# Reordered turns, waits and residuals, and the outputs' sums on GpSimd, in a gated recurrence

### What does this kernel compute?

```python
x = x + attention(x, cond)        # 16 heads, 2 keys each, then W_proj + b_proj
# recurrence over t, with xz, xr, xh = x @ W_z, x @ W_r, x @ W
def step(h, xs):
    z = sigmoid(xzt + h @ U_z + vz)      # vz = cond @ C_z + b_z, and so on
    r = sigmoid(xrt + h @ U_r + vr)
    hh = tanh(xht + r * h @ U + vh)
    h_new = (1.0 - z) * h + z * hh
    return (h_new, h_new)
x = x + states
```

### Which lines change?

Seven things are changed. The early turns use banks 0, 1, 4 (or 5) and 6 (or 7) in place of 0 and 1 alone, and the products of the offset come behind them. One warm-up product stands behind each half of the key and value products, and one more behind both (three in place of two). The condition's products for C and Z come before the first half of the attention, and VectorE's residuals are put behind them. One attention block moves from step 1 to step 2, and a turn from step 2 to step 1. In the first step of a group, the wait for x_lo stands before piece 8 of R in place of before piece 3. The wait for the r gate's read of its bank is taken per half, before each piece. And the output's sum is two operations on GpSimd, a scaling and an addition, in place of one on VectorE; VectorE's next write of the same h buffer waits for the scaling.

```diff
-        ATTEND_AT = dict(zip((1, 3, 4, 5, 7, 8, 9, 11), [(1, g) for g in range(G)]))
+        ATTEND_AT = dict(zip((2, 3, 4, 5, 7, 8, 9, 11), [(1, g) for g in range(G)]))
-        TURN_AT = {2: (2, 0), 6: (2, 1), 10: (2, 2), 13: (3, 0), 17: (3, 1), 21: (3, 2), 25: (3, 3)}
+        TURN_AT = {1: (2, 0), 6: (2, 1), 10: (2, 2), 13: (3, 0), 17: (3, 1), 21: (3, 2), 25: (3, 3)}
...
                 if o % 2:
                     i.then_inc(kv_made, 1)
-            warm(2, 7)
+                    warm(1, 7)
+            warm(1, 7)
...
+            def turns_early(s, act_bank, dve_bank):
+                pe.wait_ge(x_in[s], 16)
+                pe.wait_ge(xT_act, s)
+                turn(s, 0, 0)
+                pe.wait_ge(xT_dve, s)
+                turn(s, 1, 1)
+                pe.wait_ge(dq_act, s + 1)
+                turn(s, 2, act_bank)
+                pe.wait_ge(dq_dve, s + 1)
+                turn(s, 3, dve_bank)
+
             pe.wait_ge(dkv_ready, 2)
-            pe.wait_ge(x_in[0], 16)
-            turn(0, 0, 0)
-            turn(0, 1, 1)
-            (products of the offset into bank 3)
-            pe.wait_ge(xT_act, 1)
-            turn(0, 2, 0)
-            pe.wait_ge(xT_dve, 1)
-            turn(0, 3, 1)
+            turns_early(0, 4, 6)
...
             pe.wait_ge(blk_ready, 4)
-            pe.wait_ge(s_ready, 3)
+            pe.wait_ge(wp_in, 16)
+            pe.wait_ge(s_ready, 1)
             n_products(0, 2)
             n_products(1, 3)
-            (the four turns of slice 1 in banks 0 and 1)
+            turns_early(1, 5, 7)
+            pe.wait_ge(n_act, 1)
+            (products of the offset into bank 2)
...
-            attend_early(0)
             pe.wait_ge(cond_w_in, 16 * 3)
             for g in (C, Z):
                 v_products(g, OUT_BANK)
+            attend_early(0)
             attend_early(1)
...
-            def project(g, which, grp):
+            def project(g, which, grp, read=None, count=0):
                 for m, k, n in PIECES[which]:
+                    if read:
+                        pe.wait_ge(read[m], count)
...
-            BEHIND = [((R, 3, 9),), ...
+            BEHIND = [((R, 3, 8), (R, 8, 9)), ...
-            BEHIND_OUT = [((R, 3, 10),), ...
+            BEHIND_OUT = [((R, 3, 8), (R, 8, 10)), ...
...
+                        if g == R and a == 8 and v == 0:
+                            pe.wait_ge(x_lo_ready, KC * (grp + 1) + 1)
+                        if g == R and t:
+                            i = project(g, slice(a, b), grp + 1, r_ready, t)
+                        else:
+                            i = project(g, slice(a, b), grp + 1)
...
                     if v == 0 and more:
                         pe.wait_ge(x_hi_ready, KC * (grp + 1) + 1)
-                        pe.wait_ge(r_ready[KC - 1], t)
...
                     pe.wait_ge(x_hi_ready, KC * (grp + 2))
-                    if grp:
-                        pe.wait_ge(x_lo_ready, KC * (grp + 1) + 1)
...
-            for m in range(KC):
-                residual_early(0, m, 0, TS)
             dve.wait_ge(v_made, 2)
             condition(0, C, OUT_BANK)
             condition(1, Z, OUT_BANK)
             rest_of_u(0, R)
             for m in range(KC):
+                residual_early(0, m, 0, TS)
+            for m in range(KC):
                 residual_early(1, m, 0, GS)
             for k in range(KC):
                 rest_of_x1(0, k)
+            condition(2, R, IN_BANK)
             for m in range(KC):
                 residual_early(1, m, GS, TS)
-            condition(2, R, IN_BANK)
...
+                if t > 1:
+                    dve.wait_ge(h_less_ready, t - 1)
                 in_parts(now, zc, keep[:], ALU.subtract, zc_ready, t + 1,
                          hs_ready, t + 2, h16, h16_ready, t + 1)
-                nc.vector.scalar_tensor_tensor(
-                    out=y, in0=now, scalar=1 / H_SCALE, in1=xT[:, :, t, :],
-                    op0=ALU.mult, op1=ALU.add).then_inc(y_ready, 1)
+                residual(t, 1)
                 if rounds:
                     rest_of_x1(grp + 1, 1)
                 if t == 1:
                     rest_of_x1(1, 1)
-                residual(t, 1)
+
+        @block.gpsimd
+        def _(pool):
+            for t in range(LAST):
+                pool.wait_ge(h16_ready[1][KC - 1], t + 1)
+                if t:
+                    pool.wait_ge(y_ready, t)
+                nc.gpsimd.tensor_scalar(h_less[:], hs[:, t % 2], 1 / H_SCALE, None, ALU.mult).then_inc(h_less_ready, 1)
+                pool.wait_ge(h_less_ready, t + 1)
+                nc.gpsimd.tensor_tensor(y_of(t // 2)[:, :, :, t % 2], h_less[:], xT[:, :, t, :], ALU.add
+                                        ).then_inc(y_ready, 1)
```

More of the change, by code:

```diff
@@ L108, in build @@
         zc = sb("zc", [P, KC, B])
+        h_less = sb("h_less", [P, KC, B])
         x_less = sb("x_less", [P, KC, B])
@@ L171, in build @@
         h16_ready = [[sem(f"h16_{n}_ready{k}") for k in range(KC)] for n in range(2)]
+        h_less_ready = sem("h_less_ready")
         x_less_ready = sem("x_less_ready")
@@ L174, in build @@
         yT_ready = sem("yT_ready")
+        y_last_ready = sem("y_last_ready")
         o_dve = sem("o_dve")
@@ L307, in turn @@
                 i.then_inc(turned, 1)
-            pe.wait_ge(dkv_ready, 2)
-            pe.wait_ge(x_in[0], 16)
-            turn(0, 0, 0)
-            turn(0, 1, 1)
[L314 to L319, removed]
-            pe.wait_ge(xT_act, 1)
-            turn(0, 2, 0)
-            pe.wait_ge(xT_dve, 1)
-            turn(0, 3, 1)
+            def turns_early(s, act_bank, dve_bank):
[8 more added lines that the diff above has]
+                turn(s, 3, dve_bank)
+            pe.wait_ge(dkv_ready, 2)
+            turns_early(0, 4, 6)
             def n_products(n, bank):
@@ L333, in _ @@
             pe.wait_ge(blk_ready, 4)
-            pe.wait_ge(s_ready, 3)
+            pe.wait_ge(wp_in, 16)
+            pe.wait_ge(s_ready, 1)
             n_products(0, 2)
             n_products(1, 3)
[L338 to L344, removed]
+            turns_early(1, 5, 7)
+            pe.wait_ge(n_act, 1)
+            for j in range(2):
+                for jj in range(2):
+                    i = mm(ps[:, 2, j:j + 1], wp[:, jj, j * P:(j + 1) * P], bias[:, NV + jj:NV + jj + 1],
+                           start=(jj == 0), stop=(jj == 1))
+            i.then_inc(x_off_made, 1)
             pe.wait_ge(consts_ready, 5)
-            pe.wait_ge(dq_act, 2)
-            pe.wait_ge(dq_dve, 2)
             pe.wait_ge(xT_act, 4)
@@ L384, in _ @@
             scores_early(3)
-            pe.wait_ge(n_act, 1)
+            pe.wait_ge(s_ready, 3)
             n_products(2, 2)
@@ L502, in _ @@
             BEFORE = [((R, 0, 3),), ((C, 0, 2),), (), ((C, 7, 9),)]
-            BEHIND = [((R, 3, 9),), ((R, 9, 12), (Z, 0, 3), (C, 2, 4)), ((Z, 3, 6), (C, 4, 7)), ((Z, 6, 12), (C, 9, 12))]
+            BEHIND = [((R, 3, 8), (R, 8, 9)), ((R, 9, 12), (Z, 0, 3), (C, 2, 4)), ((Z, 3, 6), (C, 4, 7)), ((Z, 6, 12), (C, 9, 12))]
             BEFORE_OUT = [((R, 0, 3),), ((C, 0, 5),), ((C, 5, 10),), ((C, 10, 12),)]
-            BEHIND_OUT = [((R, 3, 10),), ((R, 10, 12), (Z, 0, 2)), ((Z, 2, 6),), ((Z, 6, 12),)]
+            BEHIND_OUT = [((R, 3, 8), (R, 8, 10)), ((R, 10, 12), (Z, 0, 2)), ((Z, 2, 6),), ((Z, 6, 12),)]
             BEFORE_1 = [(), (), ((C, 0, 2),), ((C, 2, 5),)]
@@ L523, in pieces @@
                             pe.wait_ge(z_ready, t + 1)
-                        i = project(g, slice(a, b), grp + 1)
+                        if g == R and a == 8 and v == 0:
[4 more added lines that the diff above has]
+                            i = project(g, slice(a, b), grp + 1)
                     return i
@@ L592, in _ @@
                 pe.wait_ge(o_ready, T // 4 - 1 + k)
-                pe.wait_ge(y_ready, T + k)
+                pe.wait_ge(y_ready, LAST)
+                pe.wait_ge(y_last_ready, k + 1)
                 nc.tensor.transpose(ps[:, k, 0:P], y_of(T // 2 - 1)[:, k].rearrange("p b t -> p (b t)"), ident
@@ L619, in _ @@
             turned_back_in(0, 0, 0)
-            turned_back_in(0, 2, 0)
+            turned_back_in(0, 2, 4)
             n_copy(0, 2)
             turned_back_in(1, 0, 0)
-            turned_back_in(1, 2, 0)
+            turned_back_in(1, 2, 5)
             act.wait_ge(s_ready, 2)
@@ L773, in _, with turned_in @@
             nc.vector.tensor_reduce(s_off[:], s_all[:], mybir.AxisListType.X, ALU.add).then_inc(s_ready, 1)
-            def turned_in(s, q):
+            def turned_in(s, q, bank):
                 dve.wait_ge(turned, 4 * s + q + 1)
-                nc.vector.tensor_copy(quarter_of(s, q), ps[:, 1].rearrange("p (k u n) -> p k u n", k=KC, u=2)
+                nc.vector.tensor_copy(quarter_of(s, q), ps[:, bank].rearrange("p (k u n) -> p k u n", k=KC, u=2)
                                       ).then_inc(xT_dve, 1)
@@ L783, in n_copy @@
```

(17 more changed lines are left out.)

### Where does the old version spend its time?

The page is one execution under the profiler, slowest core; times in us unless marked ns, Lnnn a source line. Parts: engine busy times, 40 slices in busy tenths (PEclk is TensorE's granted clock), DMA queues, the critical chain, the costliest instruction groups (busy, mean ns, idle before and its releaser), DMA issues.

```text
span 239.1 us, 8618 instructions
## 1 busy us (share of the span) xinstructions
PE 227.4 (95%) x3437; PEld 203.6 (85%) x3437; DVE 192.9 (81%) x1019; ACT 122.9 (51%) x463; POOL 0.2 (0%) x4
## 2 busy tenths in 40 slices
PE   8998999989999999999999999999999898989993
PEld 4875889889889999999998989898989898989762
DVE  2745598897988898989898988888897878787774
ACT  2234864544536555555555454545455656464442
POOL 0000000000000000000000000000000000000000
PEclk9999999999999999999999999999999999999998
DMA  7998000000000000000000000000002112121222
GB/s 210 389 358 342 4 1 4 3 0 3 4 3 0 3 4 3 4 0 3 4 3 0 3 4 3 0 4 4 3 0 69 69 56 80 47 92 48 88 91 88
DMA packets 9047, 12.49 MB, mean 52 GB/s; under 512 B 816, under 2 KB 8496, under 8 KB 8496
## 3 DMA queue, kind: packets, MB, share of 16 engines
q1 hardware_dynamic: 8464, 11.42, 13.5%
q10 hardware_dynamic: 544, 0.52, 0.7%
HBM read 7.75 MB, written 4.19 MB: 50 GB/s over the span
## 4 chain that ended last, share of the span: by engine, by line
PE 87%; DVE 7%; ACT 2%; issue 2%; ACTq 0%
PE ps L270 68%; PE ps L468 6%; PE ps L306 3%; PE ps L496 3%; PE ps L274 2%; PE ps L294 2%; DVE rh L864 1%; PE ps L328 1%; ACT r_g L696 1%; DVE w_lo L814 1%; PE ps L284 1%; DVE rh L863 1%; DVE x_lo L834 1%; DVE rh L870 1%; PE ps L355 1%
## 5 line engine op out<-in xcount | busy, mean ns | idle before, releaser
L270 PE MATMUL ps<-h,u 128*128 128x64 f16 x1512 | 61.5, 194 | 0.4
L270 PEld LDWEIGHTS ps<-h,u 128*128 128x128 f16 x1512 | 52.2, 98 | 5.9 <-issue 1.1
L270 PE MATMUL ps<-x_hi,w_lo 128*128 128x256 f32 x192 | 53.7, 296 | 1.9 <-DVE x_lo L834 1.6
L270 PE MATMUL ps<-x_hi,w_hi 128*128 128x256 f32 x192 | 52.9, 304 | 1.7 <-ACT r_g L696 0.9
L696 ACT ACTIVATE r_g<-ps 128x64 f32<-128x64 f32 x126 | 21.3, 221 | 49.2 <-PE ps L270 48.8
L716 ACT ACTIVATE c_g<-ps 128x64 f32<-128x64 f32 x128 | 21.7, 222 | 38.6 <-PE ps L270 38.6
L270 PEld LDWEIGHTS ps<-x_hi,w_lo 128*128 128x128 f32 x192 | 36.3, 189 | 3.8 <-issue 3.8
L864 DVE TENSOR_TENSOR rh<-r_g,hs 128x64 f16<-128x64 f32 x126 | 28.0, 222 | 14.1 <-ACT r_g L696 11.4
L270 PEld LDWEIGHTS ps<-x_hi,w_hi 128*128 128x128 f32 x192 | 35.5, 188 | 3.3 <-issue 2.0
L270 PE MATMUL ps<-rh,u 128*128 128x64 f16 x756 | 37.1, 194 | 0.2
L270 PE MATMUL ps<-x_lo,w_hi 128*128 128x256 f32 x192 | 34.6, 288 | 0.0
(11 more groups left out here) (80 smaller groups left out, 261.1 us busy)
## 6 DMA issues: line engine op xcount, KB each, us to landing
xn<-in_x SPq DMA_DIRECT2D x4, 1024.0 KB, 9.5
out<-turned_back SPq DMA_DIRECT2D x32, 128.0 KB, 2.1
wkv<-in_L_cond_W_kv ACTq DMA_DIRECT2D x2, 256.0 KB, 3.6
wqT<-in_W_qT SPq DMA_DIRECT2D x1, 256.0 KB, 4.2
wp<-in_L_cond_W_proj SPq DMA_DIRECT2D x1, 256.0 KB, 7.7
w_rec<-in_L_cond_U_z SPq DMA_DIRECT2D x1, 256.0 KB, 8.7
w_rec<-in_L_cond_U_r SPq DMA_DIRECT2D x1, 256.0 KB, 8.8
w_rec<-in_L_cond_U SPq DMA_DIRECT2D x1, 256.0 KB, 9.7
```

The costliest lines, as they stand in the source:

```text
L270: return mm(dst, lhsT, rhs, start=False, stop=False, skip_group_check=True)
```

### How long did it take before?

| | |
|---|---|
| median of 3 runs | 241.06 us |
| profiled execution | 240.84 us, span 239.1 us |
| TensorE matmul busy | 227.4 us (95%) |
| TensorE weight loads busy | 203.6 us (85%) |
| VectorE busy | 192.9 us (81%), 1019 instructions |
| ScalarE busy | 122.9 us (51%) |
| GpSimd busy | 0.2 us, 4 instructions |
| chain that ended last | PE 87%, DVE 7%, ACT 2%, issue 2% |

### What did the forecast say?

The prediction took TensorE as the limit in the loop, with VectorE's work nearly all hidden. 241.06 - 0.8 (early turns) - 1.5 (groups' first steps) = 238.8 us; it predicted 238.7 us, range 236.2 to 241.7 us.

### Did it help?

New time over old: 1.0586, so slower.

The changed kernel took 255.29 us (median of 4 runs, 254.63 to 257.44) against 240.95 us for the kernel before (4 runs). The ratio is 1.0586, with a 95% interval of 1.0489 to 1.0683: 5.9% slower. The ratios in this document come from the single runs, without one slow run of the kernel before (244.98 us), and can differ in the last digits from the ratio of two medians.

What follows compares the result with a forecast made beforehand.

Steps and rivals of the forecast that it cites:

- the reordering: Before the loop and in the first step of each group of four: 0.8 us and 1.5 us off.
- the move to GpSimd: In each step, the output's sum, 0.28 us on VectorE and off the chain, goes to GpSimd: counted as nothing.
- the strongest way to a slower kernel: At r times h, GpSimd's reads and writes slow VectorE by 0.1 us per step: 6.3 us more, so 245 us.
- A kernel slower by over 2%: Whole kernel: the outcome slower by over 2%, chance 0.06, against 0.85 for within 2% and 0.09 for faster.
- 0.8 us before the loop: Early turns: about 1.0 us of TensorE's waits and issue goes, a third warm-up product costs about 0.2 us.
- 1.5 us at the groups' first steps: Projections waiting for x's low part (1.6 us) and the r gate (0.9 us): 1.5 of 2.5 us back.

### Why was the prediction wrong?

**The main cause.** The output's sum was moved to GpSimd, where its addition of two tiles starts just as VectorE makes the second half of r times h from two tiles of the same on-chip memory. VectorE's operation then waits for GpSimd's reads, 0.26 us in the mean in each of 63 steps: the operations that make the two halves of it take 350 ns in the mean in place of 222 ns, 16.1 us in all, and the steps are longer by as much: 3.38 us in the mean between 80 and 170 us, against 3.11 us in the kernel before. With the sum put back on VectorE and everything else kept, the halves fall back to 222 ns and the kernel takes 237.84 us. With only the move made in the kernel before, it takes 257.2 us. Counted from the first projection to the end, which leaves out the part before the loop, the kernel before takes 205.5 us, the reordering alone 203.4 us, the reordering with a fill of zeros in place of GpSimd's addition 204.6 us, and the whole change 220.5 us: 15.9 of the 17.1 us that the move costs come with the addition.

**The step that failed.** The prediction counted nothing for the move to GpSimd, because the operation moved was off the chain and GpSimd had a whole step of 3.1 us for its two. Both were true. Taking the operation off VectorE brought nothing (238.48 us with the fill, 237.84 us with the sum on VectorE). In the kernel after, GpSimd idles 2.16 us between two steps' work, and VectorE never waits for the scaling. What was left out is what the new operations do to their neighbours: they run at one moment of each step, next to r times h, for which TensorE's products wait. The step that failed is this term put at nothing: it measured 16 us.

**The rival.** The prediction did name the strongest way to a slower kernel rightly in kind: GpSimd's operations start just as VectorE turns to r times h, and reads and writes of both slow VectorE, with 0.1 us per step and 245 us. No row stood behind the 0.1 us. The measured hold is 0.26 us per step, so 63 x 0.26 = 16.4 us and not 6.3 us, and on GpSimd's side it is reads and not writes: with two fills on GpSimd, over 0.5 us of writes at the same place, the kernel took 238.65 us and the halves 222 ns. A kernel slower by over 2% was given a chance of 0.06, with no row of GpSimd in the trace before to say that the move was safe. That absence was read as zero cost; it should have widened the range.

The Trainium skill, SBUF — State Buffer (Who interferes with whom), says that a VectorE instruction with two SBUF inputs contends with a GpSimd instruction that reads SBUF and not with one that only writes. The runs agree: 350 ns in the mean for the halves against the addition, 222 ns against the fills. The same page of the Trainium skill (SBUF: two separate sides) says that whichever starts first has the pair of ports that they share for the whole instruction, while the other fully blocks. Here the wait is real but shorter than the span in the profile: 88 ns behind a scaling of x whose span is 658 ns, with the held half ended 0.17 us before that span in one step, and the measurement decides.

**The reordering** was forecast to gain 2.3 us (0.8 us before the loop, 1.5 us at the groups' first steps). With the sum on VectorE the kernel is at 0.9845 of the kernel before (0.9815 to 0.9875), 3.5 us less between the medians (241.31 and 237.84 us), with 2.7 us between the two profiled spans. The mechanism held. TensorE's waits for the low part of x (1.6 us) and for the r gate (0.9 us) in front of the projections are gone from the list of waits, and so is the 0.88 us wait before the first scores. The forecast of this part was small by about 0.4 to 1.2 us. Of the 2.7 us between the spans, 0.5 us lie before the first projection (33.52 us before, 33.02 us with the sum on VectorE, and 32.35 us in the changed kernel, whose prologue is the same) and 2.1 us behind it. How the gain divides among the early turns, the two waits and the moved attention block was not tried.

**Where the fault could not be seen.** TensorE's busy share is 95% before and after. What shows the loss is the step's length: r times h starts at 112.31 us and at 115.68 us in two neighbouring steps of the kernel after, 3.37 us apart, and steps took about 3.11 us before. And r times h is the one operation that grew among its equals: the new h, of the same line and shape, stayed at 222 ns.

### What carries over to other kernels?

That an engine is idle and the work is off the chain does not make a move to it free: ask which operation of the neighbour the work will run beside. An addition of two tiles on GpSimd next to VectorE's two-input operation in front of TensorE's products cost 0.26 us each time, while fills did not hold it, and the same addition let go only behind that operation cost about 14 us less in total. When one engine's operation grows in the mean, compare it with another group of the same shape before looking for a general cause.

### What did the runs show of the hardware?

- GpSimd's two-input addition of 128x128 float32 has a span of 0.46 us where nothing holds it, 0.575 us in the mean in the kernel after, and up to 0.71 us behind VectorE's making of x's low part (with the addition put behind r times h). A fill of the same size takes 0.22 us. One operation of VectorE did scaling and addition in 0.28 us.

```profile
96.09 0.46 POOL L943 TENSOR_TENSOR xn<-h_less,xT 128x128 f32<-128x128 f32 x1 [0.92 <-DVE rh L878]
```

- The same kind of VectorE operation is held or not by the moment. In the kernel after, at 95.48 us, the first half of rh (r times h) takes 0.23 us although it starts 0.07 us before the end of the span of GpSimd's scaling, and only the second half, right behind the start of the addition, takes 0.48 us.
- VectorE's residual, one input of which is in PSUM, was not held. With the addition delayed behind r times h it started at 96.06 us, the addition at 96.09 us, and it took 0.35 us; its 48 instances took 340 to 348 ns there (mean 345), against a mean of 344 ns before.
